# A macaron layer on one core: half of the last phase's shared FFN units placed before the last routed tiles

### Which function is being tuned?

```python
x = x + 0.5 * ffn(layernorm(x))
x = x + attention(layernorm(x))          # 8 heads, 2 kv heads, window of 32
x = x + 0.5 * ffn(layernorm(x))

def ffn(x):                              # x: tokens x 128, E = 8 experts, F = 512
    probs = softmax(x @ gate_w.T)
    top_w, sel = top_k(probs, 2)
    combine = ...                        # top_w over its sum, spread over the experts
    h = gelu(einsum('th,ehf->tef', x, W1) + b1)
    y = einsum('tef,efh->teh', h, W2) + b2
    out = einsum('teh,te->th', y, combine)
    return out + gelu(x @ sW1 + sb1) @ sW2 + sb2
```

### What does the change do?

Of the eight shared units of phase 3, the four of block `g` = 0 move ahead of the 23 routed tiles; the four of `g` = 1 stay behind them. The routed tiles of phase 3 thus stand at steps 97 to 119 and the last four shared units at 120 to 123. The turns and evictions of the tiles' rows, the stores of blocks 0 and 1 and the load of the last results move by four steps with them. The table `KNOWN`, the step at which a phase's rows and weights may first be fetched, is split into two with the values it had.

```diff
-ORDER = [..., ("R", 2, 0, RT), ("S", 2, 0, 1), 
-         ("R", 3, 0, RT), ("S", 3, 0, 1), ("none", 8)]
+ORDER = [..., ("R", 2, 0, RT), ("S", 2, 0, 1),
+         ("S", 3, 0), ("R", 3, 0, RT), ("S", 3, 1), ("none", 8)]
...
 PE_AT:
-    ('xtr', 3, 0): 92.51, ('xtr', 3, 1): 93.51, ('xtr', 3, 2): 96.51, ... ('xtr', 3, 9): 107.01,
-    ('xtr', 3, 10): 110.51, ('xtr', 3, 11): 110.52,}
+    ('xtr', 3, 0): 96.51, ('xtr', 3, 1): 97.51, ('xtr', 3, 2): 100.51, ... ('xtr', 3, 9): 111.01,
+    ('xtr', 3, 10): 114.51, ('xtr', 3, 11): 114.52,}
 ACT_AT: every ('xevict', 3, q) likewise by four steps
 SP_AT:
-    ('load_y', 2): 88, ('store', 0): 95, ('store', 1): 99, ('load_y', 3): 119, ('store', 2): 131, ('store', 3): 131.5,}
+    ('load_y', 2): 88, ('store', 0): 99, ('store', 1): 103, ('load_y', 3): 123, ('store', 2): 131,
+    ('store', 3): 131.5,}
 
 ROWS_AHEAD, WEIGHTS_AHEAD = 8, 4
-KNOWN = [7, 19, 60, 90]
+ROWS_FROM, WEIGHTS_FROM = [7, 19, 60, 90], [7, 19, 60, 90]
 
-def ahead(r, by):
-    return max(STEP[ROUTED[max(r - by, 0)]], KNOWN[UNITS[ROUTED[r]].ph])
+def ahead(r, by, no_sooner):
+    return max(STEP[ROUTED[max(r - by, 0)]], no_sooner[UNITS[ROUTED[r]].ph])
```

More of the change, by code:

```diff
@@ L90 @@
     ('tr', 3, 2): 81.51, ('tr', 3, 3): 81.515, ('logits', 3): 82.51, ('pos', 3): 84.51, ('idx', 3): 89.51,
-    ('xtr', 3, 0): 92.51, ('xtr', 3, 1): 93.51, ('xtr', 3, 2): 96.51, ('xtr', 3, 3): 96.52, ('xtr', 3, 4): 96.53,
-    ('xtr', 3, 5): 101.01, ('xtr', 3, 6): 102.01, ('xtr', 3, 7): 104.51, ('xtr', 3, 8): 105.51, ('xtr', 3, 9): 107.01,
-    ('xtr', 3, 10): 110.51, ('xtr', 3, 11): 110.52,}
+    ('xtr', 3, 0): 96.51, ('xtr', 3, 1): 97.51, ('xtr', 3, 2): 100.51, ('xtr', 3, 3): 100.52, ('xtr', 3, 4): 100.53,
+    ('xtr', 3, 5): 105.01, ('xtr', 3, 6): 106.01, ('xtr', 3, 7): 108.51, ('xtr', 3, 8): 109.51, ('xtr', 3, 9): 111.01,
+    ('xtr', 3, 10): 114.51, ('xtr', 3, 11): 114.52,}
 ACT_AT = {
@@ L111 @@
     ('xevict', 2, 9): 79.51, ('xevict', 2, 10): 79.52, ('xevict', 2, 11): 79.53, ('xn', 7): 79.54, ('tanh', 3): 84.51,
-    ('xevict', 3, 0): 92.01, ('xevict', 3, 1): 93.01, ('xevict', 3, 2): 96.51, ('xevict', 3, 3): 96.52,
-    ('xevict', 3, 4): 96.53, ('xevict', 3, 5): 101.01, ('xevict', 3, 6): 102.01, ('xevict', 3, 7): 104.51,
-    ('xevict', 3, 8): 105.51, ('xevict', 3, 9): 107.01, ('xevict', 3, 10): 110.51, ('xevict', 3, 11): 110.52,}
+    ('xevict', 3, 0): 96.01, ('xevict', 3, 1): 97.01, ('xevict', 3, 2): 100.51, ('xevict', 3, 3): 100.52,
+    ('xevict', 3, 4): 100.53, ('xevict', 3, 5): 105.01, ('xevict', 3, 6): 106.01, ('xevict', 3, 7): 108.51,
+    ('xevict', 3, 8): 109.51, ('xevict', 3, 9): 111.01, ('xevict', 3, 10): 114.51, ('xevict', 3, 11): 114.52,}
 DVE_AT = {
@@ L477, in _ @@
                 for r in range(4 * RT):
-                    if ahead(r, WEIGHTS_AHEAD) == n:
+                    if ahead(r, WEIGHTS_AHEAD, WEIGHTS_FROM) == n:
                         copy_weights(r)
@@ L562, in _ @@
                 for r in range(4 * RT):
-                    if ahead(r, ROWS_AHEAD) == n:
+                    if ahead(r, ROWS_AHEAD, ROWS_FROM) == n:
                         gather(r)
```

### What did one profiled run look like?

One profiled execution on the slowest core, in us unless ns is written; L12 is line 12 of the kernel. 1 busy time (PEld: TensorE's weight loads), 2 busy tenths in 40 slices (PEclk: granted clock), 3 DMA queues, 4 the chain that ended last, 5 costly groups with the idle time before them and its releaser, 6 DMA issues.

```text
span 372.3 us, 10763 instructions
## 1 busy us (share of the span) xinstructions
PE 314.2 (84%) x3591; PEld 269.3 (72%) x3599; DVE 170.5 (46%) x623; ACT 240.8 (65%) x666; POOL 203.9 (55%) x220
## 2 busy tenths in 40 slices
PE   0692999999736998999895789999999699979991
PEld 0372988989636867899775588899888488868881
DVE  6997248400026479464782658826457330000005
ACT  4971577778624968959531787995974268847640
POOL 5206677777774875124417775745442577776500
PEclk9996799999976899999996999999999989989998
DMA  7793755555263244101136233324223745553131
GB/s 233 233 240 94 258 175 169 153 195 184 79 197 128 96 161 106 66 37 57 61 128 223 97 102 125 103 85 136 89 65 107 261 139 193 194 141 104 37 121 56
DMA packets 39222, 50.51 MB, mean 136 GB/s; under 512 B 5803, under 2 KB 23296, under 8 KB 39170
## 3 DMA queue, kind: packets, MB, share of 16 engines
q1 hardware_dynamic: 33192, 37.73, 29.5%
q0 software_dynamic: 5888, 12.07, 12.5%
q10 hardware_dynamic: 90, 0.03, 0.0%
HBM read 16.32 MB, written 9.18 MB: 68 GB/s over the span
## 4 chain that ended last, share of the span: by engine, by line
PE 52%; POOL 13%; issue 11%; DVE 11%; ACT 6%; DMA 6%; SPq 1%; DVEq 0%; ACTq 0%
PE y L619 16%; POOL xg L498 7%; PE z L583 5%; POOL yd L506 5%; PE y L634 4%; PE z L585 4%; PE z L584 4%; PE m L801 3%; PE y L622 3%; DVE x L1212 2%; DMA xg<-xr,from_row 2%; PE m L680 2%; PE m L654 2%; ACT h L877 2%; PE m L789 2%
## 5 line engine op out<-in xcount | busy, mean ns | idle before, releaser
L877 ACT ACTIVATE h<-z,w_tile 128x128 f32<-128x128 f32 x368 | 105.2, 373 | 40.0 <-PE z L585 37.6
L506 POOL DMA_INDIRECT yd<-ysb,to_row x92 | 91.7, 997 | 58.0 <-ACT ysb L890 38.6
L498 POOL DMA_INDIRECT xg<-xr,from_row x92 | 91.4, 993 | 58.6 <-issue 40.8
L619 PE MATMUL y<-w,h 128*128 x736 | 105.2, 288 | 0.0
L619 PEld LDWEIGHTS y<-w,h 128*128 128x128 f32 x736 | 93.0, 197 | 1.4
L583 PE MATMUL z<-xgt,w_tile 128*128 128x128 f16 x368 | 71.0, 229 | 12.1 <-ACT xgt L934 5.6
L584 PE MATMUL z<-xgt,w_tile 128*128 128x128 f16 x368 | 70.6, 227 | 0.0
L585 PE MATMUL z<-xgt,w_tile 128*128 128x128 f16 x368 | 70.6, 227 | 0.0
L583 PEld LDWEIGHTS z<-xgt,w_tile 128*128 128x128 f16 x368 | 37.2, 101 | 19.5 <-issue 8.6
L934 ACT ACTIVATE xgt<-m 128x512 f16<-128x512 f16 (+1 forms) x48 | 27.1, 590 | 25.0 <-PE m L680 24.8
L1112 DVE SCALAR_TENSOR_TENSOR x<-y,x 128x512 f32<-128x512 f32 x8 | 5.5, 690 | 79.7 <-PE y L639 79.7
(11 more groups left out here) (197 smaller groups left out, 468.1 us busy)
## 6 DMA issues: line engine op xcount, KB each, us to landing
w_tile<-w SPq DMA_DIRECT2D x92, 258.0 KB
stage<-yd SPq DMA_DIRECT2D x8, 512.0 KB, 4.4
stage<-in_L_ffn_W_dram SPq DMA_DIRECT2D x8, 256.0 KB, 6.2
xr<-xs SPq DMA_DIRECT2D x8, 256.0 KB, 2.6
w<-in_L_ffn_W_dram SPq DMA_DIRECT2D x8, 256.0 KB, 4.8
xg<-xr,from_row POOLq DMA_INDIRECT x92, 2.7
yd<-ysb,to_row POOLq DMA_INDIRECT x92, 2.6
x<-in_L_attn_x_dram SPq DMA_DIRECT2D x4, 256.0 KB, 4.4
```

The source lines that it names most:

```text
L498: pool.indirect_dma_start(out=xg[:, r % XR, :], out_offset=None, in_=xr[ph], in_offset=bass.IndirectOffsetOnAxis(ap=from_row[:, ph, i:i + ...
L506: pool.indirect_dma_start(out=yd[ph], out_offset=bass.IndirectOffsetOnAxis(ap=to_row[:, ph, i:i + 1], axis=0), in_=ysb[:, r % YR, :], in_o ...
L619: pe.matmul(to, h32[:, u % HB, c * P:(c + 1) * P], w2[:, bass.ds(e, 1), c, :].rearrange("p a d -> p (a d)"), start=(c == 0), stop=False, s ...
L877: op = act.activation(h32[:, u % HB, cols], z[:, u % 2, cols], ACT.Gelu, bias=bias[:, c:c + 1], scale=1 / WS)
```

### How fast was the old version?

| | before |
|---|---|
| median of 3 runs (lowest to highest) | 375.26 us (374.29 to 377.11) |
| the profiled execution | 374.08 us |
| its span | 372.3 us |
| mean granted TensorE clock | 0.945 |
| busy: PE / ACT / POOL / DVE | 84% / 65% / 55% / 46% |
| chain that ended last: PE / POOL / issue / DVE | 52% / 13% / 11% / 11% |
| loads of the routed results (`stage<-yd`), issue to landing | 4.4 us |

### What was predicted before the run?

Bound in turn by TensorE's wait for gathered rows, GpSimd's pace, then TensorE; 365.06 + 2 - 6.2 = 360.9 us, but the load lands at 362.0, so 3.1 us gained: 372.2 us, range 369.4 to 374.8.

### Did it help?

Change in run time: -0.83%.

| | before | after |
|---|---|---|
| median | 376.16 us | 373.16 us |
| lowest to highest | 374.29 to 377.72 | 371.87 to 374.41, and one of 586.61 |
| the profiled execution, its span | 374.08, 372.3 us | 373.79, 372.0 us |

The ratio is 0.9917, with a 95% interval of 0.9898 to 0.9937: 3.1 us less. The ratio compares the fast runs alone: one run of the changed kernel took 586.61 us and is left out of it.

The account below looks back on a forecast made before the run.

Parts of the forecast that it names:

- The tail: Behind the last routed tile: four shared units fewer, 6.2 us less TensorE work, cut short by the load of routed results.
- The hole: TensorE's 4.1 us wait before the first routed tile: takes in the units; tile about 4 us later, its result about 2.
- The delay of the last tile: End of the routed tiles: GpSimd's first scatter moves by 2 us, and the paced stretch and last tile move with it.
- The load: Load of routed results before the combination: issued at 357.6 us, takes 4.4 us, lands at 362.0 and sets the start.
- The slower rival: Routed tiles start a full 6 us later, GpSimd passes all on, the load stands bare behind the last tile: 376.5 us.

### Why was the prediction right?

The forecast was 372.2 us, 3.1 us less than before, with 369.4 to 374.8 as its range; measured were 373.16 us, by the ratio 0.9917 also 3.1 us less than the runs of before beside it. The main cause: the four shared units no longer stand behind the last routed tile, which lets the final combination start 3.01 us earlier (71.15 instead of 74.16 us after the phase's first gather), while ahead of the tiles they cost only part of what they take. The terms, one by one; times given from the first gather are of one trace each:

- **The tail.** The prediction took four units of 1.54 us, 6.2 us, from behind the last tile, and said that the load of the routed results would cut the gain short. With the four units left out altogether, and nothing put ahead, the combination started 5.3 us earlier, and VectorE still waited 1.06 us for that load; the timed runs took 6.5 us less (5.0 to 7.9). In the changed kernel it waits 1.05 us. This term was right (5.06 us by its own numbers: 355.60 + 4.4 against 365.06).
- **The hole.** It said that the 4.1 us hole before the first routed tile, and the slow clock behind it, would hold most of the four units, and that the first routed tile would come about 4 us later, its result 2 us. The tile came 3.4 us later, its first scatter 1.25 us. The slow stretch is gone: granted clock 1.00 from 296 to 302 us, where it was 0.72. With four more units ahead, no hole was left, and the scatter came another 6.6 us later.
- **The delay of the last tile.** It carried the delay of the first scatter through unchanged, as 2 us at the last tile. The total was nearly right, 2.43 us, but its make-up was not, and that the two agree is luck. The first scatter was 1.25 us later and not 2. GpSimd's pace passed 1.18 us of it on to a turn of gathered rows, 40 us into the phase, at which TensorE stalls in both orders (2.24 us before, 2.35 us in the changed kernel). The other 1.25 us arose behind it, and the prediction had no such term: the granted clock then stays at half for 3.4 us in the old order and for 6.8 us in the changed one, and the next two tiles took 5.43 us and 6.56 us. The same 3.4 us stand in a second trace of the old order, and the same 6.8 us in two more with four units ahead. With the last turns of rows put later, the stall and the half clock went in both orders, and the last scatters were then 0.78 us apart instead of 2.43. That edit takes away the stall and the half clock together; why the half clock lasts longer in the changed order is not shown, nor whether it does so in every timed run.
- **The load.** It gave 4.4 us from issue to landing, by the median of all eight loads. It took 3.98 us. This and the 0.45 us by which the load was issued later than foreseen cancel.
- **The slower rival** was that the tiles start the full 6 us later and GpSimd passes it on. The four units of the change did not do this; the next four did. With all eight ahead the first scatter came 6.58 us later than with four, the last one 4.43 us, and the kernel took 378.12 us.

The size of the delay is the weakest number here. With the four units both ahead and behind, two sets of timed runs gave 0.75 and 1.8 us more than before, where their traces gave 2.62 and 2.25 us. So the sum was right with two sizes off by less than half a microsecond each, in opposite ways. What the prediction did not see is that the late stall holds back more than the change gains: without it, in both orders, the change was worth 4.65 us in the traces instead of 3.0, and with the three last turns of rows later the changed kernel took 368.63 us.

### What carries over to other kernels?

Work that fills a wait at the start of a stage is cheap only up to the hole and the slow clock behind it; beyond that it delays all that is paced by its first result. Here four units of 6.2 us together put the first scatter 1.25 us later, and the next four another 6.6 us. Work that covers the return of the last results should be cut only until that return shows: here the load showed by 1 us with four units behind the last tile, and taking the last four away left the time from the last scatter to the combination as it was (6.42 and 6.40 us). A piece of in-order work that waits for a slow producer should stand as late as its consumer allows: moving three turns by at most three steps gave 3.4 us in the old order and 5.0 us in the new one by the traces, more than the change itself.

### What did the runs show of the hardware?

The length of the half clock did not follow the length of the stall. Stalls of 2.24 and 2.66 us, in the old order, were followed by 3.4 us of half clock; stalls of 2.35, 2.45 and 2.51 us, with four units ahead, by 6.8 us. In the order with all eight units ahead, stalls of 1.74 and 0.53 us, with TensorE busy for 14.45 of 18 us, were followed by none. What decides it was not tested. Times of the same instructions ahead of the change differed between executions by up to 3.9 us (290.90 to 294.78 us), more than the effect under study.
